# Ternary threshold search: counting whole-number keys with a Sign on ScalarE instead of marking passes on VectorE

### What is the reference?

```python
def _sparse_ternary_linear(x, W, b, sparsity):
    absW = jnp.abs(W)
    scale = jnp.mean(absW)
    thresh = jnp.quantile(absW, sparsity)      # sparsity = 0.5
    q = jnp.sign(W) * (absW > thresh).astype(W.dtype)
    return jnp.einsum('bnd,hd->bnh', x, q * scale) + b
```

### What was edited?

The weights' absolute values, read as integers, are split in a high half (15 bits, as the sign is zero) and a low half of 16 bits. Both halves are kept as whole numbers in f32 keys. The first 15 steps of the search go by the high half; then the keys are rebuilt once: a weight whose high half equals the one found keeps its low 16 bits as key, the others are pushed below or above all of these, and 16 steps follow on them. A trial lies half way between two whole numbers, so that ScalarE's Sign of (trial - key), with its running sum, is +1 or -1 for each key and the sum is twice the count less the number of keys. VectorE only compares the total with a rank brought to that form and moves the trial (two small operations). The counts and the ones are rounded f32 (F32R) for TensorE. At the end `tally` puts both halves together to the found bits, and ScalarE counts what is at or below them in the same way.

```diff
@@ -64,6 +64,7 @@
 ROW = 4 * DH + 2 * H
 K_COS, K_SIN, KEY_W = DH, 3 * DH, 4 * DH
 SEARCHED = 31
+HIGH_BITS = 15
 
 
 def reuse(eng, done, n, bufs=2):
@@ -295,11 +296,14 @@
         absw = sb("abs_w", [128, 2, N_W // 128])
         below = sb("below", [128, 2, N_W // 128], BF16)
         above = sb("above", [128, 2, N_W // 128])
+        key = sb("search_keys", [128, 2, N_W // 128])
+        trial = sb("trial_key", [128, 2])
+        high = sb("found_high_half", [128, 2])
         found = sb("found_bits", [128, 2], I32)
-        trial = sb("trial_bits", [128, 2], I32)
-        bit = sb("bit", [128, 2], I32)
-        keep = sb("keep", [128, 2], I32)
-        counts = sb("counts", [128, 2])
+        halves = sb("found_halves", [128, 2, 2], I32)
+        step = sb("kept_step", [128, 2])
+        counts = sb("counts", [128, 2], F32R)
+        ones_r = sb("ones_rounded", [128, 128], F32R)
         rank = sb("rank", [128, 4])
         per = sb("per_partition", [128, 4])
         least = sb("least_per_partition", [128, 2])
@@ -366,11 +370,12 @@
         vf_ready = s("v_weighted_ready")
         state_done = s("state_summed")
         state_kept = s("state_kept")
-        below_ready = s("quantile_below")
+        trial_ready = s("quantile_trial")
         counted = s("quantile_counted")
         summed = s("quantile_summed")
         kept = s("quantile_bit_kept")
-        marked = s("quantile_at_or_below")
+        found_ready = s("quantile_found")
+        ones_rounded = s("ones_rounded_ready")
         weights_summed = s("weights_summed")
         tallied = s("quantile_tallied")
         totalled = s("quantile_totalled")
@@ -462,6 +467,7 @@
 
             pe.wait_ge(first_constants, 16 * len(F.first_loads))
             pe.wait_ge(centred, 1)
+            pe.wait_ge(ones_rounded, 1)
             embed(1, 0)
             for n, front_, middle, back in steps():
                 if front_:
@@ -471,7 +477,7 @@
                     pe.wait_ge(counted, 2 * searched(n - 1))
                     if n > 3:
                         pe.wait_ge(state_kept, n - 3)
-                    pe.matmul(sum_p, quant.ones[:], counts[:], start=True, stop=True).then_inc(summed, 1)
+                    pe.matmul(sum_p, ones_r[:], counts[:], start=True, stop=True).then_inc(summed, 1)
                 if front_:
                     embed(n, 2)
                 if middle:
@@ -516,6 +522,13 @@
         @block.scalar
         def _(act):
 
+            def count_under(m, to):
+
+                return nc.scalar.activation(below[:, m, :], key[:, m, :], ACT.Sign, bias=trial[:, m:m + 1], scale=-1.0,
+                                            accum_out=to)
+
+            act.wait_ge(preset, 9)
+            nc.scalar.copy(ones_r[:], quant.ones[:]).then_inc(ones_rounded, 1)
             act.wait_ge(constants, 16 * len(loads))
             nc.scalar.activation(decay[:, 1, :], decay[:, 0, :], ACT.Exp, scale=-1.0).then_inc(prep_a, 1)
             nc.scalar.mul(w_k[:], F.w_lat[:, D:D + 2 * D + 4 * H], 0.5).then_inc(prep_a, 1)
@@ -587,18 +600,19 @@
                 if searched(n):
                     i = searched(n)
                     reuse(act, summed, i, 1)
+                    act.wait_ge(trial_ready, i)
                     for m in range(2):
-                        act.wait_ge(below_ready, 2 * (i - 1) + m + 1)
-                        nc.scalar.activation(below[:, m, :], below[:, m, :], ACT.Copy, accum_out=counts[:, m:m + 1])\
-                            .then_inc(counted, 1)
+                        with nc.allow_low_precision(reason="whole numbers up to 1152"):
+                            count_under(m, counts[:, m:m + 1]).then_inc(counted, 1)
                 if n == 4:
 
+                    act.wait_ge(counted, 2 * searched(n))
                     for m in range(2):
-                        nc.scalar.activation(above[:, m, :], absw[:, m, :], ACT.Copy, accum_out=per[:, 2 + m:3 + m])\
+                        nc.scalar.activation(below[:, m, :], absw[:, m, :], ACT.Copy, accum_out=per[:, 2 + m:3 + m])\
                             .then_inc(weights_summed, 1)
+            act.wait_ge(found_ready, 1)
             for m in range(2):
-                act.wait_ge(marked, m + 1)
-                nc.scalar.activation(below[:, m, :], below[:, m, :], ACT.Copy, accum_out=per[:, m:m + 1]).then_inc(tallied, 1)
+                count_under(m, per[:, m:m + 1]).then_inc(tallied, 1)
             act.wait_ge(own.xt_done, 1)
             nc.scalar.copy(own.xn_t[:], own_t_p).then_inc(own.xt_copied, 1)
 
@@ -726,8 +740,7 @@
                     prep(tt(sin[part][:, :, 0:8], F.rope_cs[:, :, 1, 0:8], w(8, 16), ALU.mult))
                     prep(tt(sin[part][:, :, 8:16], F.rope_cs[:, :, 1, 8:16], w(0, 8), ALU.mult))
                 prep(ts(row[:, :, 0:4 * DH], row[:, :, 0:4 * DH], float(DH) ** 0.5, None, ALU.mult))
-                prep_v.mark(nc.vector.memset(found[:], 0))
-                prep_v.mark(nc.vector.memset(bit[:], 1 << 30))
+                prep_v.mark(nc.vector.memset(trial[:], 2.0 ** (HIGH_BITS - 1) - 0.5))
 
             def prepare_powers():
                 row, C4 = F.row, 1 + PT
@@ -750,7 +763,22 @@
                 prep(tt(rank[:, 2:3], rank[:, 1:2], rank[:, 0:1], ALU.is_gt))
                 prep(tt(rank[:, 1:2], rank[:, 1:2], rank[:, 2:3], ALU.subtract))
                 prep(tt(rank[:, 2:3], rank[:, 0:1], rank[:, 1:2], ALU.subtract))
+                prep(ts(rank[:, 3:4], rank[:, 1:2], 2.0, -float(N_W), ALU.mult, ALU.add))
                 prep(stt(absw[:], absw[:], -1.0, absw[:], ALU.mult, ALU.max))
+                prep(ts(bits(above), bits(absw), 16, None, ALU.logical_shift_right))
+                nc.vector.tensor_copy(key[:], bits(above)).then_inc(trial_ready, 1)
+
+            def bits(x):
+                return x[:].bitcast(I32)
+
+            def search_low_half():
+
+                for m in range(2):
+                    steps_v.mark(ts(key[:, m, :], key[:, m, :], high[:, m:m + 1], 65536.0, ALU.subtract, ALU.mult))
+                steps_v.mark(ts(bits(above), bits(absw), 0xffff, None, ALU.bitwise_and))
+                steps_v.wait(dve)
+                steps_v.link(dve, ts(key[:], key[:], 65536.0, -65536.0, ALU.min, ALU.max))
+                tt(key[:], key[:], bits(above), ALU.add).then_inc(trial_ready, 1)
 
             def prepare_a():
 
@@ -768,22 +796,22 @@
                 reuse(dve, xn_ready, PT * (n - 1) + c + 1, PT)
                 tt(xc[:, c, :], h_p(n, c), b_c[:], ALU.add).then_inc(xc_ready, 1)
 
-            def try_bit(i):
-
-                reuse(dve, kept, i, 1)
-                steps_v.link(dve, tt(trial[:], found[:], bit[:], ALU.bitwise_or))
-
-            def mark_below(m):
-
-                ts(below[:, m, :], absw[:, m, :], trial[:, m:m + 1].bitcast(F32), None, ALU.is_lt).then_inc(below_ready, 1)
-
             def keep_bit(i):
 
+                place = HIGH_BITS - i if i <= HIGH_BITS else SEARCHED - i
                 dve.wait_ge(summed, i)
-                steps_v.link(dve, ts(keep[:], sum_p, rank[:, 1:2], None, ALU.is_le))
-                steps_v.link(dve, tt(keep[:], keep[:], bit[:], ALU.mult))
-                tt(found[:], found[:], keep[:], ALU.bitwise_or).then_inc(kept, 1)
-                steps_v.link(dve, ts(bit[:], bit[:], 1, None, ALU.logical_shift_right))
+                ts(step[:], sum_p, rank[:, 3:4], 2.0 ** place, ALU.is_le, ALU.mult).then_inc(kept, 1)
+                dve.wait_ge(kept, i)
+                last = stt(trial[:], trial[:], -2.0 ** (place - 1), step[:], ALU.add, ALU.add)
+                if i == HIGH_BITS:
+                    steps_v.link(dve, last)
+                    steps_v.link(dve, nc.vector.tensor_copy(high[:], trial[:]))
+                    steps_v.mark(nc.vector.memset(trial[:], 2.0 ** (SEARCHED - HIGH_BITS - 1) - 0.5))
+                    search_low_half()
+                elif i == SEARCHED:
+                    steps_v.link(dve, last)
+                else:
+                    last.then_inc(trial_ready, 1)
 
             def own_stats():
 
@@ -806,9 +834,12 @@
             def tally():
 
                 f = found[:].bitcast(F32)
-                dve.wait_ge(kept, SEARCHED)
-                for m in range(2):
-                    ts(below[:, m, :], absw[:, m, :], f[:, m:m + 1], None, ALU.is_le).then_inc(marked, 1)
+                steps_v.mark(nc.vector.tensor_copy(halves[:, 0, :], high[:]))
+                steps_v.link(dve, nc.vector.tensor_copy(halves[:, 1, :], trial[:]))
+                steps_v.mark(ts(found[:], halves[:, 0, :], 16, None, ALU.logical_shift_left))
+                ts(trial[:], trial[:], 0.5, None, ALU.add).then_inc(found_ready, 1)
+                steps_v.wait(dve)
+                steps_v.link(dve, tt(found[:], found[:], halves[:, 1, :], ALU.bitwise_or))
                 dve.wait_ge(weights_summed, 2)
                 for m in range(2):
                     steps_v.mark(ts(above[:, m, :], absw[:, m, :], f[:, m:m + 1], 3e38, ALU.is_le, ALU.mult))
```

(7 more changed lines are left out.)

### Where does the old version spend its time?

The page is one execution under the profiler, slowest core; times in us unless marked ns, Lnnn a source line. Parts: engine busy times, 40 slices in busy tenths (PEclk is TensorE's granted clock), DMA queues, the critical chain, the costliest instruction groups (busy, mean ns, idle before and its releaser), DMA issues. The chain is left out here.

```text
span 1029.3 us, 18428 instructions; the slowest of 8 cores (1014.2 to 1029.3 us)
## 1 busy us (share of the span) xinstructions
PE 844.2 (82%) x6091; PEld 702.9 (68%) x6091; DVE 732.3 (71%) x2338; ACT 511.7 (50%) x1231; POOL 511.1 (50%) x901
## 2 busy tenths in 40 slices
PE   3788999999999999987557999997881883999963
PEld 3676777777777777775545778775671883888852
DVE  2589999999999999997455555754423575677741
ACT  1556666666666666664023244334312770358652
POOL 3155666665566666655456445554304652024434
PEclk9889999999999999996677999997896996599975
DMA  6521222222122222210100010000006410111100
GB/s 185 153 93 47 93 93 93 93 93 88 65 80 92 94 93 93 94 60 1 62 25 7 1 40 24 1 9 9 8 13 160 107 54 27 25 33 26 30 20 20
DMA packets 31241, 61.81 MB, mean 60 GB/s; under 512 B 10353, under 2 KB 24522, under 8 KB 26954
## 3 DMA queue, kind: packets, MB, share of 16 engines
q1 hardware_dynamic: 31146, 60.64, 19.0%
HBM read 56.82 MB, written 3.80 MB: 59 GB/s over the span
## 5 line engine op out<-in xcount | busy, mean ns | idle before, releaser
L435 PE MATMUL banks<-p_w_tok_centred,p_pixels 128*128 128x192 f32 x1152 | 210.3, 334 | 21.9 <-DMA p_pixels<-pre_pixels 21.9
L435 PEld LDWEIGHTS banks<-p_w_tok_centred,p_pixels 128*128 128x128 f32 x1152 | 195.1, 194 | 41.0 <-issue 24.1
L457 PE MATMUL banks<-p_v_weighted,p_k_features 128*128 128x68 f32 x576 | 75.7, 289 | 32.9 <-POOL p_k_features L668 32.9
L457 PEld LDWEIGHTS banks<-p_v_weighted,p_k_features 128*128 128x128 f32 x576 | 71.2, 202 | 40.6 <-POOL p_k_features L668 40.6
L668 POOL TENSOR_TENSOR p_k_features<-p_k_positive_part,p_k_exp 64x192 f32<-64x192 f32 (+1 forms) x128 | 92.2, 740 | 2.5
L444 PE MATMUL banks<-p_w_latent_outputs,p_lat 128*128 128x432 f32 x192 | 77.4, 540 | 4.3 <-DVE p_lat L853 4.3
L643 POOL TENSOR_TENSOR p_k_rotated<-p_k_rotated,p_r_k 128x576 f32<-128x576 f32 x32 | 37.4, 1167 | 82.6 <-DVE p_r_k L922 82.6
L592 ACT ACTIVATE p_below<-p_below 128x1152 bf16<-128x1152 bf16 x62 | 71.9, 1166 | 0.0
L538 ACT ACTIVATE p_junk<-p_xc 128x192 f32<-128x192 f32 x96 | 34.8, 362 | 61.7 <-DVE p_xc L769 61.7
L778 DVE TENSOR_SCALAR p_below<-p_abs_w,p_trial_bits 128x1152 bf16<-128x1152 f32 x62 | 60.6, 978 | 1.1
L1121 PE MATMUL banks<-a_xf_t,f_w_gu 96*128 96x256 f32 (+1 forms) x224 | 53.6, 386 | 4.9 <-DVE a_scores L1528 4.2
(11 more groups left out here) (406 smaller groups left out, 2185.5 us busy)
## 6 DMA issues: line engine op xcount, KB each, us to landing
p_pixels<-pre_pixels SPq DMA_DIRECT2D x32, 1152.0 KB, 5.3
a_pixels<-pixels SPq DMA_DIRECT2D x6, 768.0 KB, 4.6
c_h_in<-h_after_b SPq DMA_DIRECT2D x26, 48.0 KB, 2.2
c_h_res<-h_after_b SPq DMA_DIRECT2D x26, 48.0 KB, 2.2
out<-c_h_new SPq DMA_DIRECT2D x26, 48.0 KB, 2.0
h_after_b<-b_h_new SPq DMA_DIRECT2D x13, 93.8 KB
p_abs_w<-q_w SPq DMA_DIRECT2D x2, 576.0 KB, 10.9
h_after_a<-a_h_new SPq DMA_DIRECT2D x6, 192.0 KB, 2.0
```

The lines of the kernel that those rows point to most:

```text
L435: last = pe.matmul(h_p(n, c), pixels[:, p, k, c * 128:(c + 1) * 128], w_c[:, k, :], start=(k == 0), stop=(k == PIX_T - 1))
L457: last = pe.matmul(state_p[:, g * 4 * VE:(g + 1) * 4 * VE], k_f[:, p, c, 4 * g:4 * g + 4, :].rearrange("p a b -> p (a b)"), v_f[:, p, c, 4 ...
```

### What were the times without the change?

| | |
|---|---|
| time, median of 3 runs | 1036.2 us (1034.78 to 1036.84) |
| span of the profiled execution, slowest core | 1029.3 us |
| spans of the 8 cores | 1014.2 to 1029.3 us |
| busy over the span: PE / DVE / ACT / POOL | 844.2 / 732.3 / 511.7 / 511.1 us |
| busy from 100 to 400 us, the prefix loop (sum of three stretches of 100 us): PE / DVE / ACT / POOL | 280.2 / 289.4 / 198.7 / 184.8 us |
| granted TensorE clock from 100 to 400 us | 1.00 |
| VectorE's marking passes, 62 | 60.6 us, 978 ns each |
| ScalarE's counting passes, 62 | 71.9 us, 1166 ns each |

### What was expected?

TensorE, close to its limit in the prefix loop but waiting for GpSimd's k features, was the bound: 0.95 us times 30 steps gives 28; 28 - 8 - 2 + 2 = 20 us saved. Predicted 1017 us, from 1007 to 1031.

### Did it help?

The kernel after takes 1011.4 us (median; before 1036.5 us in the same comparison).

The account below looks back on a forecast made before the run.

Parts of the forecast that it names:

- The step and its place: Prefix loop: third bias addition 0.8 us earlier, ending TensorE's wait for k features; 0.95 us a step with the count sum.
- The second marking pass pays little: VectorE, prefix loop: this pass ran while VectorE would have waited for the next embedding, so removing it gains little.
- The first marking pass makes the addition late: VectorE, prefix loop: bit bookkeeping and this pass delay the third bias addition; without the pass it starts 0.8 us earlier.
- The sum of the counts in one pass: TensorE, prefix loop: one rounded pass in place of two of 247 ns saves about 0.15 us a step.
- The rebuilding of the keys: Once, between two bias additions: five or so VectorE passes, 9 us, of which TensorE loses about 8.
- The two other single terms: Key shift and conversion at the start: 2 us lost; final marking passes gone: 2.1 us saved.
- The prediction's single terms: Three one-off terms: low half of the search -8 us, key conversion at the start -2, final marking passes +2.

### Why was the prediction right in its sum, and wrong in the share of the second marking pass?

**The main cause.** The kernel is 25 us faster (1011.4 against 1036.5 us) because TensorE no longer waits for GpSimd's k features ahead of the state sums in the steps of the prefix loop: the stretch from the transposes to the state sums fell from 1.67 to 0.66 us, and the whole step from 13.72 to 12.68 us. The features had been late for two reasons, both of them search work on VectorE that the change took out: the third tile's bias addition, from which the token norm and then the features follow, came 0.68 us too late behind the bit bookkeeping and the first marking pass, and the features themselves took 2.88 us in place of 2.35, as the second marking pass ran into them.

**The step and its place: right; the size given to it: partly luck.** The prediction took TensorE's wait of 0.80 us a step for features, traced it back through GpSimd and ScalarE to the late bias addition, and gave it 0.95 us a step together with the shorter sum of the counts. Measured are 1.03. With the bias addition alone moved ahead of the old search work, in the kernel before, the time fell to 1020.0 us, though no work was taken out. But the step fell by 0.35 us only, to 13.37, and 0.30 of the 0.80 us of waiting stayed: the late addition made about 0.5 of it, not all, and the rest hung on the second marking pass. With two idle passes of VectorE put back ahead of that addition, in the kernel after, the time rose to 1036.3 us, with VectorE only 89% busy. What counted was when VectorE did its work, not how much of it there was.

**"The second marking pass pays little": wrong.** The prediction priced it by VectorE's own idle time and saw that it filled a stretch in which VectorE would have waited. With a spare pass at each of the two old places the step was 13.20 us; with only the one ahead of the bias addition it was 12.68, the length without any. So the pass behind the key products costs 0.52 us a step, through GpSimd: its feature additions take 2.88 us with it and 2.35 without, in the middle of the chain that TensorE waits for. The page showed it before the change: features of 740 ns each on average, in a kernel where the same operation takes 593 when VectorE leaves it alone. The Trainium skill, page "SBUF — State Buffer", section "Who interferes with whom", has VectorE in a mode with two ports, which its copies, casts and tensor-scalar operations can enter, share a pair of ports with GpSimd; whoever issues first keeps the pair for the whole instruction. The trace agrees as to who is held up: VectorE's bit shift on 128x2 numbers, a tensor-scalar operation, took 1.15 us when it began 0.06 us behind GpSimd's value weighting, and 0.16 us with the order changed, away from it; and the value weighting grew from 1.17 to 1.70 us beside a pass that began 0.14 us ahead of it, by 0.53 us where 0.67 of the pass were left.

**"The first marking pass makes the addition late": right for the kernel before, but not by itself.** One pass put back in the kernel after, at that place, costs nothing (1010.1 us): 1.4 us of idle time take it in. Before, the place held 2.6 us of search work in a window of 1.8 us (from the second bias addition to the end of the third embedding), and 1.0 us of that was the bit shift waiting for GpSimd. The change took out the pass and the shift, and moves the trial in one operation that ends 0.06 us before GpSimd's starts. With two passes there, 2.45 us, the addition is late again. With one spare pass at each of the two old places the step is 13.20 us, still 0.52 below the 13.72 of the kernel before: 0.11 of that is the shorter sum of the counts, and some 0.4 us is left for the small operations, of which the shift with its wait was the longest.

**Why the sum still came out near.** A second contribution of 0.5 us beside the 0.80 should have made the gain larger than forecast; that it came out only 0.08 us above 0.95 is luck and not foresight. The two delays, 0.68 and 0.53 us, are 1.21 us together, of which TensorE had felt 1.01, and part was given back: the stretch ahead of the sum of the counts grew from 2.22 to 2.47 us, since that sum waits until VectorE has stored the state, which now is the later of the two. The same wait of 0.36 us is seen in every variant with a shorter step, also in the kernel before with only the order changed. The wait by which the prediction priced the step, 0.80 us, was also the smaller of two rows: TensorE's weight loads ahead of the state sums waited 23.3 us in 22 steps, 1.06 us each, and the stage shrank by 1.01. The sum of the prediction itself comes to 1016 us (1036.2 less 20); it named 1017.

**The sum of the counts in one pass: right.** Forecast 0.15 us a step, measured 0.11 (with the sum back in two passes the step is 12.79 us against 12.68).

**The rebuilding of the keys: mis-sized.** Forecast 9 us of passes, of which TensorE loses 8. The passes took 7.6 us, and TensorE stood idle for only 5.5; yet the two steps were 10.2 us longer (core 0), and without the rebuilding the kernel took 1000.9 us, 10.5 less. The missing part is the clock: behind the wait TensorE ran 11.6 us at a granted clock of 0.55, near the lower of its levels (1.2 GHz), and state sums of 2.12 us took 3.94. The Trainium skill, page "TensorE: Matmul & The Clock Gate", section "HAM oscillation — how this bites in real kernels", describes this, a wait behind which the next work starts slow; the trace agrees, and without the rebuilding the clock stays at 1.00.

**The two other single terms.** At the start 2 us were forecast lost for the conversion of the keys, by 2.1 us a pass over 2304 numbers; the two passes took 1.36 us each and TensorE waited 0.17 us in the next projection, so nearly nothing was lost. At the end 2 us were forecast won by the missing marking passes. Measured are, for the stretch from the last step to phase A, 4.0 us on core 0, 1.4 on core 1 and 3.1 on the average of the eight cores; on core 0 the granted clock in this stretch was 0.75 against 0.62 before, and GpSimd's last features, held up by VectorE's passes before, took 2.74 us in place of 6.13. The prediction's single terms together took 8 us from the gain; by these stretches it is about 6 us on core 0 and 7 on the average of the cores.

**The first four steps.** On core 0 they gave 8.4 us, 4.3 above 4 x 1.03, of which 2.2 us only make up for a start that was 2.2 us later. Over the eight cores they gave 4.5 us on average, little more than 4 x 1.03, so there is hardly a gain of their own. One part of it is seen in five of the eight cores: one step of 16.0 us before and 12.7 after. On core 0 TensorE had waited twice for 0.8 us close together there and had then run at a granted clock of 0.77 from 60 to 70 us, where it is 1.00 after. This was only read from the traces; the other three cores had 13.7 us in that step before.

**Left open.** What the wait for the storing of the state costs by itself, 0.25 us a step by the stages, was not tried, nor what the bit shift's wait of 1.0 us cost by itself.

### What carries over to other kernels?

Where two engines can hold each other up, price a removed operation also by the operations of the other engine that ran beside it: compare the same instruction's duration with and without company, and ask whether it lies on the chain that the busiest engine waits for. Work on an engine that has idle time is free only in the right place: the same two passes cost 0.5 or 0.8 us a step, and one of them nothing, by where they stood. A single burst in a pipelined loop costs more than the idle time it makes, if the matmuls behind it run at the lower clock.

### What did the runs show of the hardware that was not expected?

- A pass of VectorE over 128x1152 numbers (f32 in, bf16 out) beside GpSimd's operations lengthened these by 0.53 us, both times (1.17 to 1.70, 2.35 to 2.88), though the pass itself lasts 0.81 us.
- VectorE's passes over 128x2304 numbers took 1.35 us (mask, shift) and 1.36 us (integer to f32, clamp), against 2.56 us for the addition of two tensors of that size.
- ScalarE's counting pass, which now reads f32 in place of bf16 and takes the trial as an operand, went from 1166 to 1250 ns. It is not on TensorE's chain: on core 0 the second count is there 2.2 us before the sum of the counts starts. The switch to Sign brought no table load (14 in both kernels).
- An operation of VectorE on 128x2 numbers took 1.15 us where it began 0.06 us behind an operation of GpSimd, and 0.16 us where it did not.
- Idle for 5.5 us, TensorE then had a granted clock of 0.55 for 11.6 us at full work, and 1.00 after that.
